# Attention scores from the projections' own tiles, without a restack over DRAM

### What is the reference?

```python
h = (emb[x] @ W + b) * sqrt(512)
xn = layernorm(h)
q = (xn @ Wq.T).reshape(B, T, 16, 2, 16)    # 16 heads, each with two halves of 16
k = (xn @ Wk.T).reshape(B, T, 16, 2, 16)
v = (xn @ Wv.T).reshape(B, T, 16, 32)
p1 = softmax(q[:, :, :, 0] @ k[:, :, :, 0] * 16 ** -0.5)
p2 = softmax(q[:, :, :, 1] @ k[:, :, :, 1] * 16 ** -0.5)
attn = p1 @ v - lambda_full * (p2 @ v)
h = h + (rms_normalised(attn) * (1 - LAMBDA_INIT)) @ Wo.T
xq = quantised(layernorm(h))                # to whole numbers -128..127, per token
x1, x3 = split(xq @ w13.T)                  # 2 x 1408 columns
iq = quantised(rmsnorm(relu(x1) ** 2 * x3))
h = h + iq @ w2.T
```

### What does the change do?

The scores are now one float32 product a head, of 32 rows at the partitions where the projection left the head. So that the two halves of a head stay apart, k is held twice, each time with the other half's rows multiplied by 0. The parts, the DRAM scratch, the stacks and their loads are gone. Two of the four projections and the first weight splits move into the first pairs, and the loads of the other weights no longer stand behind the stacking in the queue.

```diff
-    jobs += [("QK", 0), ("LM", 0), ("QK", 1), ("FS", 0), ("FS", 1), ("QK", 2), ("FS", 2), ("FS", 3), ("QK", 3), ("LM", 1)]
-    jobs += [("FL", n) for n in range(4)]
+    jobs += [("QK", 0), ("LM", 0), ("QK", 1), ("LM", 1)]
...
-        0: [("V", (0, 0))], 1: [("V", (0, 1)), ("V", (1, 0))], 2: [("V", (1, 1))], 6: [("FS", 4), ("FS", 5), ("FL", 4)],
+        0: [("V", (0, 0)), ("V", (0, 1))], 1: [("QK", 2), ("V", (1, 0))], 2: [("V", (1, 1)), ("FS", 0), ("FS", 1)], 3: [("QK", 3)], 4: [("FS", 2), ("FS", 3), ("FL", 0), ("FL", 1)], 5: [("FL", 2), ("FL", 3)], 6: [("FS", 4), ("FS", 5), ("FL", 4)],
...
-    ("V", 0): 6, ("V", 1): 7,
+    ("V", 0): 3, ("V", 1): 6,
...
-        return [(0, 4), (1, 5), (2, 3), (4, 5)][n]
+        return [(4, 5), (6, 7), (4, 5), (7, 5)][n]
...
-            store_parts(0)
-            sp.wait_ge(stack_zero, 1)
-            for c in range(NCH):
-                if c + 1 < NCH:
-                    store_parts(c + 1)
-                sp.wait_ge(qk_stored[c], 16)
-                if c > 0:
-                    load_q(0, c)
-                load_k(c)
-
-            for c in range(NCH):
-                sp.wait_ge(scored, (c + 1) * HC)
-                load_q(1, c)
-                load_w13(2 + c)
-                if c == 0:
-                    sp.dma_start(wo[:, :, :], wo_t.rearrange("(k p) e -> p k e", p=P)).then_inc(w_in[3], 16)
+            sp.dma_start(wo[:, :, :], wo_t.rearrange("(k p) e -> p k e", p=P)).then_inc(w_in[3], 16)
+            for n in range(2, 2 * NC):
+                load_w13(n)
...
                     act.wait_ge(qk_done, 2 * n + 1)
...
-                    activation(qk_parts[:, n % 2, 0, :], b[0][:, 0:T], ACT.Copy, scale=HD ** -0.5).then_inc(qk_hi_ok, 1)
-                    act.wait_ge(qk_done, 2 * n + 2)
-                    activation(qk_parts[:, n % 2, 1, :], b[1][:, 0:T], ACT.Copy).then_inc(qk_hi_ok, 1)
+                    activation(q_all[:, n, :], b[0][:, 0:T], ACT.Copy, scale=HD ** -0.5).then_inc(q_all_ok, 1)
...
-                    dve.wait_ge(qk_hi_ok, 2 * n + 1)
-                    vec.scalar_tensor_tensor(out=qk_parts[:, n % 2, 2, :], in0=b[0][:, 0:T], scalar=HD ** -0.5,
-                                             in1=qk_parts[:, n % 2, 0, :].bitcast(F32), op0=ALU.mult, op1=ALU.subtract).then_inc(qk_lo_ok, 1)
-                    dve.wait_ge(qk_hi_ok, 2 * n + 2)
-                    vec.tensor_tensor(qk_parts[:, n % 2, 3, :], b[1][:, 0:T], qk_parts[:, n % 2, 1, :].bitcast(F32),
-                                      ALU.subtract).then_inc(qk_lo_ok, 1)
+                    dve.wait_ge(masked, 1)
+                    dve.wait_ge(qk_done, 2 * n + 2)
+                    for a in range(2):
+                        vec.tensor_scalar(k_split[:, n, a, :], b[1][:, 0:T], half_mask[:, a:a + 1], None, ALU.mult).then_inc(k_split_ok, 1)
...
                     i, hd = divmod(n, H)
-                    if hd % HC == 0:
-
-                        pe.wait_ge(stacked[i][hd // HC], 16 * (6 if n == 0 else 9 if i == 0 else 3))
-                        if n == 0:
-                            pe.wait_ge(first_q_stacked, 16 * 3)
-                    matmul(b[0][:, :], q_stack[0:SR, hd, :], k_stack[0:SR, hd, :], start=True, stop=True).then_inc(scored, 1)
+                    c, rows = hd // HC, slice(hd % HC * VD, (hd % HC + 1) * VD)
+                    pe.wait_ge(q_all_ok, c + 1)
+                    pe.wait_ge(k_split_ok, 2 * (c + 1))
+                    matmul(b[0][:, :], q_all[rows, c, i * P:(i + 1) * P], k_split[rows, c, :, :].rearrange("p a t -> p (a t)"),
+                           start=True, stop=True).then_inc(scored, 1)
```

More of the change, by code:

```diff
@@ L172, in build @@
 def build(nc, ids, emb, tok_w, tok_b, wq_t, wk_t, wv_t, wo_t, lams, subln, w13_t, w2_t, norm_w, out):
-    scratch = nc.dram_tensor("qk_parts", (NCH, P, 4, T), F32, kind="Internal").ap()
     with ExitStack() as ctx:
@@ L187, in build @@
         w13_hi = sb("w13_hi", [P, KD, 2 * F], F32R)
-        (k_stack, q_stack), (w2_hi, iq, iq_t, inner_1, q_t_1, _) = laid(
-            [("k_stack", [P, H, 2 * T], F32R), ("q_stack", [P, H, P], F32R)],
+        (k_split, q_all), (w2_hi, iq, iq_t, inner_1, q_t_1) = laid(
+            [("k_split", [P, NCH, 2, T], F32), ("q_all", [P, NCH, T], F32)],
             [("w2_hi", [P, KF, D], F32R), ("iq", [P, F], BF16), ("iq_t", [P, KF, P], F32R), ("inner_1", [P, F], F32), ("q_t_1", [P, KD, P], F32R)])
@@ L201, in build @@
             [("probs", [P, SLOTS, 2, T], F32), ("d_t", [P, 2, 2, TT, P], F32), ("attn", [P, H, VD], F32)])
-        (x_t, qk_parts), (inv_sum, ssq, rms, col, sum_sq, amax_3, q, relu, gated_0, q_t, _) = laid(
-            [("x_t", [P, KD, T], F32), ("qk_parts_sb", [P, 2, 4, T], F32R)],
+        (x_t,), (inv_sum, ssq, rms, col, sum_sq, amax_3, q, relu, gated_0, q_t) = laid(
+            [("x_t", [P, KD, T], F32)],
             [("inv_sum", [P, TT, H], F32), ("ssq", [P, TT, H], F32), ("rms", [P, TT, H], F32), ("ffn_col", [P, TT, 10], F32),
@@ L226, in build @@
         subln_col = sb("subln_col", [P, 1])
+        half_mask = sb("half_mask", [P, 2])
         bank = [ctx.enter_context(nc.psum_tensor(f"bank{n}", [P, 512], F32)) for n in range(8)]
@@ L237, in build @@
         ident_zero, ident_ok, ident_b_ok, memsets = sem("ident_zero"), sem("ident_ok"), sem("ident_b_ok"), sem("memsets")
-        stack_zero = sem("stack_zero")
+        masked = sem("masked")
         lam_sums, lam_exp, lam_ok = sem("lam_sums"), sem("lam_exp"), sem("lam_ok")
@@ L241, in build @@
         var_ok, rstd_ok, x_ok, x_turned, x_t_ok = sem("var_ok"), sem("rstd_ok"), sem("x_ok"), sem("x_turned"), sem("x_t_ok")
-        qk_done, qk_hi_ok, qk_lo_ok = sem("qk_done"), sem("qk_hi_ok"), sem("qk_lo_ok")
-        qk_stored, stacked = [sem(f"qk_stored{c}") for c in range(NCH)], [[sem(f"stacked{i}{c}") for c in range(NCH)] for i in range(TT)]
-        first_q_stacked = sem("first_q_stacked")
+        qk_done, q_all_ok, k_split_ok = sem("qk_done"), sem("q_all_ok"), sem("k_split_ok")
         v_done, v_ok = sem("v_done"), sem("v_ok")
@@ L267, in w13_part @@
             return w13_piece(w, n // 2)[:, (n % 2) * (KD // 2):(n % 2 + 1) * (KD // 2), :]
[L269 to L275, removed]
         block = ctx.enter_context(nc.Block())
@@ L294, in load_w13 @@
                 sp.dma_start(w13_piece(w13_raw, n), w13_piece(w13_t.rearrange("(k p) f -> p k f", p=P), n)).then_inc(w13_in[n], 16)
[L296 to L307, removed]
             def load_w2(n):
@@ L314, in _ @@
                 load_w13(n)
-            def store_parts(c):
-                sp.wait_ge(qk_lo_ok, 2 * (c + 1))
-                sp.dma_start(scratch[c], qk_parts[:, c % 2, :, :].bitcast(F32)).then_inc(qk_stored[c], 16)
-            store_parts(0)
-            sp.wait_ge(stack_zero, 1)
-            for c in range(NCH):
-                if c + 1 < NCH:
-                    store_parts(c + 1)
-                sp.wait_ge(qk_stored[c], 16)
-                if c > 0:
-                    load_q(0, c)
-                load_k(c)
-            for c in range(NCH):
-                sp.wait_ge(scored, (c + 1) * HC)
-                load_q(1, c)
-                load_w13(2 + c)
-                if c == 0:
-                    sp.dma_start(wo[:, :, :], wo_t.rearrange("(k p) e -> p k e", p=P)).then_inc(w_in[3], 16)
+            sp.dma_start(wo[:, :, :], wo_t.rearrange("(k p) e -> p k e", p=P)).then_inc(w_in[3], 16)
+            for n in range(2, 2 * NC):
+                load_w13(n)
             sp.dma_start(norm_b[:, :], norm_w.partition_broadcast(P)).then_inc(norm_in, 16)
@@ L376, in _ @@
                     rsqrt(col[:, n, RMS:RMS + 1], col[:, n, MS:MS + 1], 1, ms_ok, n + 1, rms2_ok)
[L377 to L381, removed]
                 elif kind == "FL":
@@ L421, in _ @@
                     act.wait_ge(qk_done, 2 * n + 1)
-                    if n >= 2:
-                        act.wait_ge(qk_stored[n - 2], 16)
-                    activation(qk_parts[:, n % 2, 0, :], b[0][:, 0:T], ACT.Copy, scale=HD ** -0.5).then_inc(qk_hi_ok, 1)
-                    act.wait_ge(qk_done, 2 * n + 2)
-                    activation(qk_parts[:, n % 2, 1, :], b[1][:, 0:T], ACT.Copy).then_inc(qk_hi_ok, 1)
+                    activation(q_all[:, n, :], b[0][:, 0:T], ACT.Copy, scale=HD ** -0.5).then_inc(q_all_ok, 1)
                 elif kind == "V" and n[1] == 1:
@@ L501, in _ @@
                     act.wait_ge(w2_in[n], 16)
-                    act.wait_ge(scored, H + k1)
+                    act.wait_ge(scored, UNITS)
                     activation(w2_hi[:, k0:k1, :], w2_raw[:, k0:k1, :], ACT.Copy).then_inc(w2_hi_ok[0], 1)
@@ L510, in _ @@
             vec.memset(vec_t[:, :, :], 1.0).then_inc(memsets, 1)
-            vec.memset(k_stack[:, :, :].bitcast(F32), 0.0).then_inc(stack_zero, 1)
+            dve.wait_ge(ident_ok, 1)
+            vec.tensor_reduce(half_mask[:, :], ident[:, :].rearrange("p (b a s) -> p a b s", b=P // VD, a=2), AX.XY, ALU.add).then_inc(masked, 1)
             def c_(i, k):
```

(6 more changed lines are left out.)

### Where does the old version spend its time?

The page is one execution under the profiler, slowest core; times in us unless marked ns, Lnnn a source line. Parts: engine busy times, 40 slices in busy tenths (PEclk is TensorE's granted clock), DMA queues, the critical chain, the costliest instruction groups (busy, mean ns, idle before and its releaser), DMA issues.

```text
span 168.7 us, 1931 instructions; the slowest of 8 cores (163.9 to 168.7 us)
## 1 busy us (share of the span) xinstructions
PE 133.6 (79%) x592; PEld 101.5 (60%) x592; DVE 114.8 (68%) x209; ACT 76.5 (45%) x213; POOL 61.5 (36%) x43
## 2 busy tenths in 40 slices
PE   6697899208399999796699997909959969959892
PEld 6475688105045588574566966907526858848680
DVE  4971122299852999999984999995635956997301
ACT  3022112310353999694393957604051455582500
POOL 4311000399300000579256430581921976431000
PEclk9959999975957999965555898555678999996999
DMA  2189979399766999899920000000000000000011
GB/s 37 27 232 205 340 227 354 153 199 269 172 147 135 252 310 293 196 273 231 393 92 0 6 0 0 0 0 0 0 0 4 0 0 2 0 0 0 0 66 62
DMA packets 13878, 19.73 MB, mean 117 GB/s; under 512 B 2064, under 2 KB 7312, under 8 KB 13868
## 3 DMA queue, kind: packets, MB, share of 16 engines
q1 hardware_dynamic: 13708, 19.33, 40.9%
q0 software_dynamic: 160, 0.27, 0.8%
HBM read 16.98 MB, written 2.62 MB: 116 GB/s over the span
## 4 chain that ended last, share of the span: by engine, by line
DVE 34%; PE 33%; DMA 15%; ACT 5%; issue 5%; POOL 5%; SPq 0%; DVEq 0%; ACTq 0%
DMA wqkv<-wk_t 7%; DMA qk_parts<-qk_parts_sb 6%; DVE probs L564 6%; DVE neg_max L548 5%; DVE neg_lam L544 5%; DVE attn L586 5%; PE bank L712 5%; PE bank L756 4%; PE bank L741 4%; PE bank L790 4%; DVE ratio L557 3%; PE bank L791 3%; POOL rms L364 2%; PE bank L722 2%; PE bank L728 2%
## 5 line engine op out<-in xcount | busy, mean ns | idle before, releaser
L439 ACT ACTIVATE probs<-bank,neg_max 128x256 f32<-128x256 f32 x64 | 29.6, 480 | 23.5 <-DVE neg_max L548 23.2
L384 POOL TENSOR_TENSOR w_lo<-w_raw,w_hi 128x1024 fp32r<-128x1024 f32 (+1 forms) x12 | 26.0, 2185 | 31.6 <-ACT w_hi L498 31.6
L722 PE MATMUL bank<-k_stack,q_stack 96*128 96x512 f32 x32 | 17.8, 622 | 11.8 <-DMA k_stack<-qk_parts 7.8
L548 DVE TENSOR_REDUCE neg_max<-bank 128x2 f32<-128x512 f32 x32 | 21.5, 681 | 8.1 <-PE bank L722 8.1
L741 PEld LDWEIGHTS bank<-v,d_t 128*128 128x128 f32 x128 | 20.9, 246 | 0.2 <-issue 0.2
L741 PE MATMUL bank<-v,d_t 128*128 128x32 f32 x128 | 20.5, 311 | 0.0
L774 PE MATMUL bank<-w_lo,q_t 128*128 128x512 f32 (+1 forms) x48 | 19.9, 414 | 0.0
L775 PE MATMUL bank<-w_hi,q_t 128*128 128x512 f32 (+1 forms) x48 | 18.3, 381 | 0.0
L722 PEld LDWEIGHTS bank<-k_stack,q_stack 96*128 96x128 f32 x32 | 7.1, 237 | 18.6 <-issue 10.4
L564 DVE SCALAR_TENSOR_TENSOR probs<-probs,ratio 128x256 f32<-128x256 f32 x32 | 17.6, 592 | 0.6
L728 PE MATMUL bank<-ident,probs 128*128 128x128 f32 x64 | 13.0, 336 | 5.0 <-DVE probs L564 3.9
(11 more groups left out here) (122 smaller groups left out, 222.0 us busy)
## 6 DMA issues: line engine op xcount, KB each, us to landing
w_raw<-w_t SPq DMA_DIRECT2D x4, 1024.0 KB, 11.0
w_raw<-w_t SPq DMA_DIRECT2D x5, 768.0 KB, 13.3
qk_parts<-qk_parts_sb SPq DMA_DIRECT2D x4, 512.0 KB, 6.3
k_stack<-qk_parts SPq DMA_DIRECT2D x24, 64.0 KB, 2.8
q_stack<-qk_parts SPq DMA_DIRECT2D x21, 64.0 KB, 4.1
wqkv<-wq_t SPq DMA_DIRECT2D x1, 1024.0 KB, 7.6
wqkv<-wk_t SPq DMA_DIRECT2D x1, 1024.0 KB, 11.0
wqkv<-wv_t SPq DMA_DIRECT2D x1, 1024.0 KB, 13.5
```

The costliest lines, as they stand in the source:

```text
L384: pool.tensor_tensor(w13_part(w13_lo, n), w13_part(w13_raw, n), w13_part(w13_hi, n).bitcast(F32), ALU.subtract).then_inc(w13_lo_ok, 1)
L439: activation(probs[:, n % SLOTS, a, :], b[0][:, a * T:(a + 1) * T], ACT.Exp, bias=neg_max[:, n, a:a + 1], accum_out=sums[:, n, a:a + 1]).t ...
L548: vec.tensor_reduce(neg_max[:, n, :], b[0][:, :].rearrange("p (a t) -> p a t", a=2), AX.X, ALU.max, negate=True).then_inc(max_ok, 1)
L722: matmul(b[0][:, :], q_stack[0:SR, hd, :], k_stack[0:SR, hd, :], start=True, stop=True).then_inc(scored, 1)
```

### What were the times without the change?

| what | us |
|---|---|
| median of 3 runs (lowest to highest) | 169.66 (168.98 to 171.22) |
| span of the profiled execution, slowest core (all cores) | 168.7 (163.9 to 168.7) |
| TensorE matmul (PE) busy | 133.6 (79%) |
| VectorE (DVE) busy | 114.8 (68%) |
| ScalarE (ACT) busy | 76.5 (45%) |
| GpSimd (POOL) busy | 61.5 (36%) |

### What was expected?

The prediction took the kernel before to be bound by its DRAM detour between projections and softmax. Its terms, 19 - 7 - 7 - 2 - 2 + 3 = 4 us gained, gave 165.0 us, range 158.0 to 171.5.

### Did it help?

The kernel now needs 4.8% more time.

The changed kernel takes 177.9 us (176.71 to 180.23, 4 runs), the kernel before 169.32 us (168.5 to 171.22, 4 runs): 1.048 times the time, with a 95% interval of 1.038 to 1.059. It is slower. The ratio and its interval compare fast executions alone, since in some executions of either kernel the cores of one die run slower than the others; the medians are of all runs.

What follows compares the result with a forecast made beforehand.

Steps and rivals of the forecast that it cites:

- The pairs start 19 us earlier: Between projections and softmax: without the store and stacking loads, the first maximum starts near 25 us instead of 44.09, 19 us earlier.
- Two projections among the pairs cost 7 us of TensorE: In the pairs: two projections, 32 matmuls, move there and cost 7 us of TensorE.
- VectorE waits behind GpSimd's four weight subtractions again, 7 us: Pairs 4 and 5: four subtractions, 9.25 us of GpSimd, move there; VectorE stands up to 9 us, taken as 7.
- A float32 product of 512 columns costs 0.47 us: Scores in the pairs: 0.47 us against 0.35 before, about 4 us in all, partly hidden behind VectorE, taken as 2.
- TensorE kept busy sees the higher clock, 3 us back: Among the pairs: TensorE, kept busy from 18 us on, should see the higher clock, giving 3 us back.
- 7 + 7 + 2 + 2 - 3: In the pairs: projections 7, VectorE's stand 7, splits on VectorE and ScalarE 2, float32 scores 2, less 3 for the clock.
- The strongest way to the other side: VectorE's wait leaves TensorE idle, its clock halves, 172 us: Pairs 4 and 5: idle TensorE halves its clock, float32 scores become the limit, 6 to 8 us more; slower by over 2%: 0.21.

### Why was the prediction wrong?

The main cause: with score products of 32 rows TensorE falls to half clock early among the pairs (the steps of the attention, two heads at a time) and does not get its full clock back until they are nearly over, and at half clock it is the limit. On the slowest core of the changed kernel the granted clock is 0.51 from 52 to 104 us, the 1.2 GHz level, with TensorE busy all 52 of those microseconds; on all eight cores it is 0.50 from 57 to 100 us with TensorE busy 43.00 of 43.00. The stretch from the first to the last maximum of the scores grows from 58.0 to 83.5 us. The same kernel with products over 128 rows, which take longer each (1.72 us a pair at full clock against 1.06), took 164.8 us instead of 177.9. With 32-row products as long as those (1.91 us) it took 195.9. And the kernel before, with nothing altered but 96 rows cut to 32, went from 169.0 to 181.6 us, some 3.5 of it (an estimate) because a pair is longer with 32 rows at the same half clock too.

| kernel | first, last maximum of the scores, us | between | time, us |
|---|---|---|---|
| before, 96 rows | 44.1, 102.1 | 58.0 | 169.3 |
| after, 32 rows | 27.4, 110.9 | 83.5 | 177.9 |
| after, 128 rows | 26.0, 97.1 | 71.1 | 164.8 |
| after, 32 rows, float32r | 26.2, 96.5 | 70.3 | 163.5 |
| after, the same 32 rows for all heads | 26.5, 126.7 | 100.2 | 195.9 |
| after, no weight subtraction on GpSimd in pairs 4 and 5 | 26.1, 110.6 | 84.5 | 178.1 |
| before, 32 rows | 43.0, 112.3 | 69.3 | 181.6 |

Step by step:

- *The pairs start 19 us earlier.* Right in kind, 16.7 in size. The rest was a wait for the loads of the lambda vectors, which landed at 25.86 us and stand ahead of the second masked split (the copy of k with half its rows multiplied by 0) in VectorE's order.
- *Two projections among the pairs cost 7 us of TensorE.* It was 9.0: 5.34 and 3.70 us, the first partly below full clock.
- *VectorE waits behind GpSimd's four weight subtractions again, 7 us.* It did: two operations of 2.33 and 2.93 us in place of 0.21 and 0.88, twice, which is 8.3 us. But with these subtractions taken off GpSimd the kernel still took 178.1 us, for TensorE was the limit.
- *A float32 product of 512 columns costs 0.47 us.* Misread: each product shows as two instructions, so the profile row of four in 1.88 us was two products of 0.94. The score came near the figure all the same, 0.53 a head at full clock, because heads on different rows ran partly side by side; with all heads on the same rows a pair took 1.91 us. By the Trainium skill, "TensorE: Matmul & The Clock Gate", section "Part 3: Packing small matmuls", matmuls on different row groups run concurrently; these two numbers agree.
- *TensorE kept busy sees the higher clock, 3 us back.* This is the step that failed. On the slowest core the clock was 0.94 up to 52 us, while projections and value products ran among the pairs, and 0.51 from there to 104 us, although TensorE never paused in that time. Being busy was taken to be enough, and the form of the products was not asked about. In all, the sum let the pairs lose 15 us of the early start again (7 + 7 + 2 + 2 - 3); they lost 25.5. The same page of the Trainium skill, section "Part 1: The HAM clock gate", says that the clock follows how busy TensorE has been and that activity releases it; a TensorE that the rows show busy 52.00 of 52.00 us at 0.51 does not agree with that as read from busy time, and the measurement decides.
- *The strongest way to the other side: VectorE's wait leaves TensorE idle, its clock halves, 172 us.* The right fear, and on seven of the eight cores the trigger came as named: TensorE paused for about 2.2 us at 52 to 56 us while VectorE waited, and the clock fell. But the pause is not what decides. On the slowest core the clock fell without it; in the kernel before with 32 rows it fell between 57 and 60 us on three cores with no pause of more than 0.03 us; and in the changed kernel with products over 128 rows TensorE paused for 1.5 us at the same work and kept its clock. What the rival did not have is that the clock stays down although TensorE is busy again. The size was short too: a pair at half clock is 5.45 us or more, and nine of them passed there.

The sum of the prediction, 165 us, is close to the kernel whose clock mostly holds: 164.8 us with 128 rows. That is in part luck, for its scores take 1.72 us a pair and not 1.06, and it does not prove the other terms one by one.

The run with 128 rows is a measurement and no way out, for its scores sum the four heads of a tile. The run with float32r scores, which have no low parts, took 163.5 us: on five of eight cores the clock was still 0.50 until about 92 us (on three it was back between 81 and 85), but the scores of a pair at half clock went from 2.01 to 0.72 us. What it is in a 32-row product that the clock does not hold with, and whether 64 rows or more filler products would do, was not tried and stays open.

### What carries over to other kernels?

Before a matmul over many rows is exchanged for one over few in a long stretch, look at the granted clock there, not only at the busy share: here the product over 32 rows, shorter by itself, lost 13 us to the one over 128. When TensorE is busy all the time and the clock reads 0.5, try the form of the products before looking for gaps. Look at all cores before calling a pause the cause or ruling it out: here seven cores had one and the slowest had none. Where an operation can be read as one or two instructions, divide the count in the trace by the products in the code before taking a price from it.

### What did the runs show of the hardware?

- With score products of 32 rows TensorE stood at half clock while busy: 52.00 of 52.00 us at 0.51 on the slowest core of the changed kernel, 43.00 of 43.00 at 0.50 on all eight cores, and 48.00 of 48.00 at 0.50 (64 to 112 us) in the run with the same 32 rows for all heads.
- With 32-row products the clock fell with no pause of TensorE ahead of it, or behind pauses of 0.7 and 0.8 us; with 128-row products it stayed at 1.00 through a pause of 1.5 us on every core, and fell behind one of 2.66 us.
- Exchanging 128 rows for 32 at nearly the same duration of the scores (1.72 and 1.91 us a pair at full clock) moved the time by 31.1 us.
- The scores of two heads on different 32 rows took 1.06 us where those of two on the same rows took 1.91.
- The turning behind a 32-row product took 0.59 us at full clock and 1.04 at half; behind a 128-row product it took 0.44 at full clock, and behind the 96-row product before 0.85 at half.
